# Last group's rows picked by expert number, part of them gathered during the slot loop, tail weighting and norm moved to ScalarE

## The diff under test

For the last group, `pick[0]` and `pick[1]` stand for the token's lower and higher expert number instead of its first and second choice. GpSimd waits until `b_Y` shows that the slot tiles of all experts below the last are stored (a count worked out in `tables` and read into a register), then gathers the lower expert's rows of the first 12 token tiles; the others wait for all stores, as before. So that the count of `b_Y` stands for a landed store, the output scaling of the last group waits for the store two half tiles back instead of four. The parts of `LAST` are cut anew, ScalarE weights both rows and applies the norm, VectorE works on whole parts, the token power step of tile 15 comes later, and the output of the last group is stored by part.

```diff
-    LAST = ((0, 4), (4, 8), (8, 12), (12, 14), (14, 16))
+    LAST = ((0, 2), (2, 6), (6, 10), (10, 14), (14, 16))
+    LOWER_FIRST = 12
+    R_BEHIND = 2
...
@@ sync
-            for i in range(NT):
+            for i in range(GT):
                 sp.wait_ge(c_x, NT + i + 1)
                 sp.dma_start(out_t[:, i, :], X[:, i, :]).then_inc(s_out, 16)
+            for k, (lo, hi) in enumerate(LAST):
+                sp.wait_ge(c_x, NT + GT + k + 1)
+                sp.dma_start(out_t[:, GT + lo:GT + hi, :], X[:, GT + lo:GT + hi, :]).then_inc(s_out, 16)
...
@@ gpsimd
-                        if 1 <= t <= GT:
+                        if 1 <= t <= GT - f:
                             token_rstd(GT * G + t - 1)
...
-                    for t in range(GT):
-                        gather_last(t)
-                        if t >= TB and t % TB == 2:
-                            last_rstd(t // TB - 1)
-                    for k in range(GQ - 1, len(LAST)):
-                        last_rstd(k)
+                    lower_rows_there()
+                    for t in range(LOWER_FIRST):
+                        gather_last(t, 0)
+                    token_rstd(GT * G + GT - 1)
+                    all_rows_there()
+                    for k in range(len(LAST) + 1):
+                        if k < len(LAST):
+                            for t in range(*LAST[k]):
+                                if t >= LOWER_FIRST:
+                                    gather_last(t, 0)
+                                gather_last(t, 1)
+                        if k > 0:
+                            last_rstd(k - 1)
+            def lower_rows_there():
+                pool.wait_ge(r_pos, 4)
+                scaled = pool.value_load(lowered[0:1, 0:1], min_val=2 * 3 * NJ + R_BEHIND,
+                                         max_val=2 * 4 * NJ + R_BEHIND)
+                pool.wait_ge(b_Y, scaled)
+                pool.tensor_tensor(sumgb[:, :], sumgb[:, :], sumgb[:, :], ALU.mult)
+            def all_rows_there():
+                for r in range(R_Y):
+                    pool.wait_ge(st_y[r], 16 * uses(4 * NP, r, R_Y))
+            def gather_last(t, k):
+                pool.indirect_dma_start((yA3, yB3)[k][:, t], None, slots_out[1],
+                                        bass.IndirectOffsetOnAxis(pos[:, 1, k, t:t + 1], 0)
+                                        ).then_inc(g_y3[last_part(t)], 16)
             def last_rstd(k):
                 pool.wait_ge(c_mv, 3 * GT + k + 1)
                 ts = slice(*LAST[k])
-                pool.tensor_tensor(ars3[:, ts], ave3[:, ts], nhalf[:, 0:LAST[k][1] - LAST[k][0]], ALU.pow
-                                   ).then_inc(c_rs, 1)
+                step(pool.tensor_tensor(ars3[:, ts], ave3[:, ts], nhalf[:, 0:LAST[k][1] - LAST[k][0]], ALU.pow))
+                pool.tensor_tensor(anr3[:, ts], anr3[:, ts], ars3[:, ts], ALU.mult).then_inc(c_rs, 1)
...
@@ vector, choose(O): the last group's pick by expert number
+                if O // GO == 3:
+                    dve.wait_ge(r_m, O + 1)
+                    step(dve.tensor_tensor(gt[:, :, :, :], m01[:, :, :].unsqueeze(2).to_broadcast([P, TO, E, E]),
+                                           before[:, :, :].unsqueeze(1).to_broadcast([P, TO, E, E]), ALU.mult))
+                    step(dve.tensor_reduce(lga[:, :, :], gt[:, :, :, :], AX.X, ALU.add))
+                    for k in range(2):
+                        last = dve.scalar_tensor_tensor(out=pick[:, k, ts], in0=lga[:, :, :], scalar=float(k),
+                                                        in1=m01[:, :, :], op0=ALU.is_equal, op1=ALU.mult)
+                    step(last)
+                    return
...
@@ vector, tables(G)
+                if G == 3:
+                    dve.tensor_scalar(lowered[:, :], first[:, E - 1:E], 2.0, float(2 * 3 * NJ + R_BEHIND),
+                                      ALU.mult, ALU.add)
...
@@ vector, the tail
-                    for k in range(len(LAST)):
-                        last_sums(k)
-                        last_outs(k)
+                    token_out(i0 + GT - 1)
+                    for k in range(len(LAST) + 1):
+                        if k < len(LAST):
+                            last_sums(k)
+                        if k > 0:
+                            last_outs(k - 1)
             def last_sums(k):
...
+                lo, hi = LAST[k]
+                dve.wait_ge(c_ya, 3 * GT + k + 1)
+                step(dve.tensor_tensor(yA3[:, lo:hi], yA3[:, lo:hi], yB3[:, lo:hi], ALU.add))
...
+                dve.tensor_scalar(anr3[:, lo:hi], amv3[:, lo:hi, 0], -1.0, None, ALU.mult)
...
             def last_outs(k):
...
+                dve.wait_ge(c_nd, k + 1)
+                step(dve.tensor_tensor(yB3[:, lo:hi], yB3[:, lo:hi],
+                                       ong[:, :].unsqueeze(1).to_broadcast([P, hi - lo, D]), ALU.mult))
                 dve.wait_ge(r_xb[1], 2 * GQ)
...
+                dve.tensor_tensor(X[:, GT + lo:GT + hi, :], yB3[:, lo:hi], X[:, GT + lo:GT + hi, :],
+                                  ALU.add).then_inc(c_x, 1)
...
@@ scalar
-                wait(act, st_y[S % R_Y], 16 * (S // R_Y))
+                behind = S - R_BEHIND if S >= 2 * 3 * NJ + R_BEHIND else S - R_Y
+                wait(act, st_y[behind % R_Y], 16 * (behind // R_Y + 1))
...
-            def last_weighted(t):
...
+            def last_weighted(k):
+                lo, hi = LAST[k]
+                act.wait_ge(g_y3[k], 32 * (hi - lo))
                 act.wait_ge(r_gate, 4)
-                act.activation(yA3[:, t], yA3[:, t], ACT.Copy, scale=gate[:, 1, 0, t:t + 1]).then_inc(c_ya, 1)
+                for t in range(lo, hi):
+                    act.activation(yA3[:, t], yA3[:, t], ACT.Copy, scale=gate[:, 1, 0, t:t + 1])
+                    last = act.activation(yB3[:, t], yB3[:, t], ACT.Copy, scale=gate[:, 1, 1, t:t + 1])
+                last.then_inc(c_ya, 1)
+            def last_normed(k):
+                act.wait_ge(c_rs, 3 * GT + k + 1)
+                for t in range(*LAST[k]):
+                    last = act.activation(yB3[:, t], yA3[:, t], ACT.Identity, bias=anr3[:, t:t + 1],
+                                          scale=ars3[:, t:t + 1])
+                last.then_inc(c_nd, 1)
...
                 if f == 1:
-                    for t in range(GT):
-                        last_weighted(t)
+                    for r in range(R_Y):
+                        act.wait_ge(st_y[r], 16 * uses(4 * NP, r, R_Y))
+                    for r in range(R_BEHIND):
+                        act.activation(capn[:, r:r + 1], identf[:, 0:1], ACT.Copy).then_inc(b_Y, 1)
+                    for k in range(len(LAST) + 1):
+                        if k < len(LAST):
+                            last_weighted(k)
+                        if k > 0:
+                            last_normed(k - 1)
```

More of the change, by code:

```diff
@@ L139, in macaron_kernel @@
         ars3 = at_kb(58, [GT])
+        anr3 = at_kb(59, [GT])
         yA1 = at_kb(85, [R_C, D])
@@ L246, in macaron_kernel @@
         rtab = sb("rtab", [P, 2, NJ], I32)
+        lowered = sb("lowered", [P, 1], I32)
         var = sb("var", [P, 2, 2])
@@ L279, in macaron_kernel @@
         (p_id, p_k, p_sent, p_m, p_ws, p_c, p_mx, p_mt, p_md, p_mb, p_q, p_gam, p_w1g, p_w1h, p_w1l, p_w2h, p_w2l, p_wt, p_wtc,
-         p_g, p_gh, p_gl, p_rt, p_rc, p_rw, p_on) = (sem("p_" + n) for n in (
+         p_g, p_gh, p_gl, p_rt, p_rc, p_rw) = (sem("p_" + n) for n in (
             "identity", "constants", "rows_sent", "m", "less_row", "centred", "maxima", "maxima_T", "maxima_diag", "maxima_all", "q",
-            "gam", "w1g", "w1h", "w1l", "w2h", "w2l", "wt", "wtc", "g", "gh", "gl", "rt", "rc", "rw", "on"))
+            "gam", "w1g", "w1h", "w1l", "w2h", "w2l", "wt", "wtc", "g", "gh", "gl", "rt", "rc", "rw"))
         (r_mv, r_rs, r_nr, r_v2, r_r2, r_hh, r_hl, r_T, r_hT, r_L, r_lgd, r_ex, r_m, r_pre, r_cnt, r_sp, r_pad, r_tab,
@@ L293, in macaron_kernel @@
                 "std_row", "hid_psum", "relu_high", "relu_low", "out_psum", "out_scaled"))
-        (c_ya, c_acc, c_mv, c_rs, c_x) = (sem("c_" + n) for n in (
-            "first_weighted", "summed", "stats", "rstd", "x_updated"))
+        (c_ya, c_acc, c_mv, c_rs, c_x, c_nd) = (sem("c_" + n) for n in (
+            "first_weighted", "summed", "stats", "rstd", "x_updated", "normed"))
         (s_mv, s_rs, s_h, s_T, s_hTh, s_hTl) = (sem("o_" + n) for n in (
@@ L554, in _ @@
             mixture(1)
-            for i in range(NT):
+            for i in range(GT):
                 sp.wait_ge(c_x, NT + i + 1)
                 sp.dma_start(out_t[:, i, :], X[:, i, :]).then_inc(s_out, 16)
-            sp.wait_ge(s_out, 16 * NT)
+            for k, (lo, hi) in enumerate(LAST):
+                sp.wait_ge(c_x, NT + GT + k + 1)
+                sp.dma_start(out_t[:, GT + lo:GT + hi, :], X[:, GT + lo:GT + hi, :]).then_inc(s_out, 16)
+            sp.wait_ge(s_out, 16 * (GT + len(LAST)))
         @block.gpsimd
```

(31 more changed lines are left out.)

## The computation

```python
g = softmax(layer_norm(h, rn_g, rn_b) @ router_w.T)
top2_w, top2_idx = top_k(g, 2)
top2_w = top2_w / (sum(top2_w) + EPS_GATE)
hid = relu(layer_norm(h @ w1[e], ln_g, ln_b))       # for each expert e
expert_out = hid @ w2[e]
out = sum(expert_out[top2_idx] * top2_w)
x = x + 0.5 * layer_norm(out, on_g, on_b)
```

## Where the time went without the edit

| what | before |
|---|---|
| time, median of 3 runs (lowest to highest) | 1055.91 us (1055.68 to 1056.14) |
| the time of its execution (median; no separate one is listed for the profiled execution) / span of the profiled execution | 1055.91 us / 1051.4 us |
| TensorE matmul busy | 841.4 us, 80% |
| VectorE busy | 725.2 us, 69% |
| GpSimd busy | 561.5 us, 53% |
| ScalarE busy | 502.8 us, 48% |
| GpSimd in the chain that ended last | 16% |
| matmul busy in 980 to 990 us / 990 to 1000 us / after 1000 us | 9.82 / 0.83 / 0 us |

### Its profile

How to read it: one execution, slowest core, us unless ns; L and a number is a source line. 1 busy time by engine, 2 the same in 40 slices (tenths; PEclk the granted TensorE clock), 3 DMA queues, 4 the chain that set the end, 5 groups by cost and what they waited for, 6 DMA issues and landing times.

```text
span 1051.4 us, 26787 instructions
## 1 busy us (share of the span) xinstructions
PE 841.4 (80%) x8660; PEld 653.3 (62%) x8660; DVE 725.2 (69%) x2097; ACT 502.8 (48%) x950; POOL 561.5 (53%) x633
## 2 busy tenths in 40 slices
PE   2570499999999997888889889874999999999600
PEld 1460288887888785555546556553888888888500
DVE  5577677678788764589788865844776775777345
ACT  3563156433444563656666565432664333444311
POOL 4256232672456562687786475681326723555374
PEclk9975699999999998999999999986999999999855
DMA  9053574675666611112222112137346656665353
GB/s 315 22 176 109 134 180 100 183 191 160 142 157 161 147 62 39 45 33 55 51 52 52 32 47 53 54 128 186 95 111 179 193 140 164 166 159 152 110 151 110
DMA packets 191147, 126.06 MB, mean 120 GB/s; under 512 B 126374, under 2 KB 180906, under 8 KB 190634
## 3 DMA queue, kind: packets, MB, share of 16 engines
q1 hardware_dynamic: 177746, 89.72, 32.6%
q0 software_dynamic: 12288, 33.57, 10.7%
q10 hardware_dynamic: 984, 1.07, 0.3%
HBM read 50.89 MB, written 47.19 MB: 93 GB/s over the span
## 4 chain that ended last, share of the span: by engine, by line
PE 42%; POOL 16%; issue 14%; DVE 11%; DMA 6%; SPq 6%; ACT 5%; ACTq 0%; DVEq 0%; POOLq 0%
POOL slots_in L620 6%; PE banks L1950 4%; PE banks L1951 4%; PE banks L1952 4%; PE banks L1935 4%; PE banks L1936 4%; PE banks L1937 4%; POOL area L710 3%; PE banks L1911 2%; SPq L535 2%; DMA area<-slots_out,pos 2%; POOL area L757 2%; PE banks L1912 2%; PE banks L2040 2%; SPq L478 2%
## 5 line engine op out<-in xcount | busy, mean ns | idle before, releaser
L628 POOL TENSOR_TENSOR stds<-vare,expo 128x4 f32<-128x4 f32 x76 | 80.3, 1056 | 218.4 <-DVE vare L941 217.9
L1950 PE MATMUL banks<-w2all,area 128*128 x608 | 166.1, 273 | 4.0 <-DVE area L955 4.0
L1935 PE MATMUL banks<-area,w1h 128*128 128x256 f16 x608 | 166.9, 274 | 0.6 <-DVE area L955 0.6
L1936 PE MATMUL banks<-area,w1h 128*128 128x256 f16 x608 | 166.7, 274 | 0.0
L1937 PE MATMUL banks<-area,w1l 128*128 128x256 f16 x608 | 166.6, 274 | 0.0
L1951 PE MATMUL banks<-w2all,area 128*128 x608 | 165.7, 273 | 0.0
L1952 PE MATMUL banks<-w2all,area 128*128 x608 | 165.7, 273 | 0.0
L955 DVE SCALAR_TENSOR_TENSOR area<-banks,area 128x512 f16<-128x512 f32 x152 | 104.4, 687 | 66.0 <-ACT area L1491 65.9
L1491 ACT ACTIVATE area<-banks 128x512 f16<-128x512 f32 x152 | 89.8, 591 | 112.4 <-PE banks L1937 111.0
L620 POOL DMA_INDIRECT slots_in<-area,spos x96 | 101.9, 1061 | 52.6 <-issue 25.9
L757 POOL TENSOR_TENSOR area<-area 128x512 f16<-128x512 f32 x64 | 79.7, 1255 | 83.8 <-ACT area L1707 83.6
(11 more groups left out here) (279 smaller groups left out, 2203.9 us busy)
## 6 DMA issues: line engine op xcount, KB each, us to landing
area<-slots_in SPq DMA_DIRECT2D x76, 256.0 KB, 3.2
slots_out<-area SPq DMA_DIRECT2D x152, 128.0 KB
X<-in_L_attn_x_dram SPq DMA_DIRECT2D x8, 512.0 KB, 8.1
slots_in<-zrow SPq DMA_DIRECT2D x16, 256.0 KB, 2.5
area<-area SPq DMA_DIRECT2D x256, 16.0 KB
out_dram<-X SPq DMA_DIRECT2D x32, 128.0 KB, 2.6
area<-slots_in SPq DMA_TRANSPOSE x152
area<-in_L_ffn_w_dram SPq DMA_DIRECT2D x4, 512.0 KB, 12.9
```

The source lines that it names most:

```text
L1935: pe.matmul(o, w1h[c][m][:, bass.ds(e, 1), :], a[:, c], start=(c == 0), stop=False)
L1936: pe.matmul(o, w1h[c][m][:, bass.ds(e, 1), :], a[:, KC + c], start=False, stop=False)
L1950: pe.matmul(o, Rh[:, p % 2, k, rows], w2h[k][:, bass.ds(e, 1), :], start=(k == 0), stop=False)
```

## A guess before measuring

GpSimd's gather queue was taken to bound the tail: 20 late gathers from 995.7 end near 1028.5, the span near 1045.7, 5.7 us less. Predicted 1050.2 us, 8 times in 10 between 1046.2 and 1054.3.

## Timing with the edit

New time over old: 0.9925, so faster.

| what | before | after |
|---|---|---|
| time, median (lowest to highest) of 20 runs each | 1057.53 us (1051.55 to 1063.39) | 1049.20 us (1044.45 to 1055.68) |
| ratio to before, 95% interval | | 0.9925 (0.9903 to 0.9946) |
| the profiled execution: its time / its span | span 1051.4 us | 1048.70 us / 1046.9 us |
| start of the last output scaling on ScalarE, to the end of the span | 60.5 us | 52.7 us |
| start of the first to start of the last output scaling of the second mixture | 251.0 us | 251.6 us |

The ratio is a gain of 7.9 us (5.7 to 10.3 us), 1057.53 times 0.0075. The two spans differ by only 4.5 us because the second mixture began 2.7 us later in the profiled execution of the changed kernel (742.6 us against 739.9 us): among the profiled executions of this study that start lies anywhere from 739.9 to 749.8 us.

The account below looks back on a forecast made before the run.

Parts of the forecast that it names:

- GpSimd's queue bounds the tail: From 993.93 us on, GpSimd's queue of gathers bounds the tail: 11.00 us idle, then 32 gathers about 1.25 us apart.
- The lower experts' rows are there by the time GpSimd is free: At the slot loop's end: lower experts' last tile stored by 980 us, so the other 20 gathers start near 995.7.
- 20 gathers and three power steps in 32.8 us (995.7 to 1028.5 us): In GpSimd's tail: 20 gathers take 25 us, three power steps with multiplies and waits 7.5 us; last gather ends near 1028.5.
- 17.2 us behind the last gather (12.7 us and 4.5 us more): Last gather to span end: 12.7 us as before, plus 4.5 us for ScalarE's and VectorE's longer work and queues.
- The way to the other side, a stall of 0.6 us in each of 19 tiles: Last group's output scalings, waiting for the store two back, stall ScalarE and TensorE: 11.4 us lost, 1061.6 us; slower: 0.10.

## Afterwards

### Why the prediction held, and which of its terms were off

The forecast was 1050.2 us, 5.7 us faster; 1049.20 us were measured, and a gain of 7.9 us (5.7 to 10.3 us). That the time itself came within 1.0 us is in part luck: it was counted from 1055.91 us, the median of three runs, which lies 1.6 us below the median of twenty. The main cause is the early start of 12 of the 32 gathers of the last group: the last gather ends 36.8 us after the last output scaling begins instead of 47.8 us, 11.0 us earlier. With the early gathers kept and the tail of before put back, the kernel was 9.0 us faster than before (5.9 to 12.1 us); with the new tail kept and all 32 gathers put back behind the last store, it was 5.4 us slower (2.1 to 8.8 us).

- **GpSimd's queue bounds the tail: held up to the fourth of the five parts.** Most gathers keep the pace of 1.25 us, and the mean row is 1.0 us before and after. The Trainium skill, in Perfetto Trace Analysis (DMA Instruction — SWDGE), says that such a row ends when the descriptors are written, not when the data has moved. The trace agrees: the data of the fourth part was weighed from 1027.52 us on, 2.8 us after its last gather's row ended at 1024.70 us. The last four gathers are not what the end waited for: ScalarE had weighed their rows by 1034.51 us, and VectorE took them up at 1036.50 us, behind an earlier part.
- **The lower experts' rows are there by the time GpSimd is free: held.** The first early gather started 0.33 us after the last of GpSimd's earlier work, at 981.68 us; the forecast allowed 2 us for the register and the guard. So the other 20 gathers started 3.6 us after the last scaling began, against 3.1 us for the first gather of before: 0.5 us later, where the forecast had 1.8 us. The 12 gathers filled the wait almost exactly: GpSimd was through with them and its power step at 997.27 us, and the last store had landed by 997.04 us, when ScalarE's wait for it ended.
- **20 gathers and three power steps in 32.8 us (995.7 to 1028.5 us): 33.3 us measured (997.71 to 1030.98 us), but not by the terms named.** The agreement is in part luck. The three power steps with their multiplies and waits took 6.5 us beyond the gathers' pace, where 7.5 us were forecast: the multiply behind a power step took 0.2 us, not the 0.6 us estimated, and GpSimd waited 1.56 and 1.35 us for VectorE's statistics ahead of the first two power steps and not at all ahead of the third, where about 1 us each was forecast. In exchange two gathers were 0.48 and 0.75 us longer than 0.95 us, and the second of the 20 started 0.5 us late. Two readings of the forecast were off without weight: three power steps, not two, stood among the gathers before as well, and its terms add up to 0.15 us less for the start and 0.3 us less for this stretch than it wrote.
- **17.2 us behind the last gather (12.7 us and 4.5 us more): 15.9 us measured, the mis-sized term on the other side.** The 4.5 us were for all work added up to the last write of X, and that write did come 4.8 us later: it ended 11.7 us after the last gather, where it was 6.8 us before. What the forecast missed is that the span does not end on it. In all five traces the span ended 6.8 to 6.9 us after GpSimd's last operation, 0.2 us behind a DRAIN of 7.3 to 7.5 us in GpSimd's queue; the last store had landed 1.9 us before the end in the changed kernel and 4.0 us before it in the kernel before. GpSimd's last operation ended 9.1 us after the last gather instead of 5.9 us, and that is the 3.2 us. Of these, 2.8 us are the last part's sum, which waited behind the outputs of an earlier part on VectorE and started 5.5 us after the last gather instead of 2.8 us; the rest goes with the multiply of 0.7 us behind the last power step. The norm of the last part, its multiply and add on VectorE and its store come behind GpSimd's last operation and cost nothing here. No run moved GpSimd's last operation by itself.
- **The way to the other side, a stall of 0.6 us in each of 19 tiles: it did not come.** In the trace one scaling of the last group, the last of all, waited for a store, 1.12 us; with the same distance and no early gathers it waited 0.84 us for TensorE, as before. With the store distance of before put back, the second mixture from first to last scaling took 251.9 us, against 251.6 us. In the four traces of changed kernels this stretch is 251.6 to 252.4 us, against 251.0 us before; where these 0.6 to 1.4 us come from was not tried.

The sum, from the traces and from the last output scaling on: 0.5 us later start, and 33.3 us instead of 44.8 us from the first late gather to the end of the last, so 11.5 - 0.5 = 11.0 us earlier; then 3.2 us more behind it: 7.8 us. The forecast's 5.7 us fell short by 1.3 us at the start and 1.3 us behind the last gather, and was 0.5 us too fast between: 5.7 + 1.3 + 1.3 - 0.5 = 7.8 us.

15 us of gathers were moved and 11.0 us came back at the last gather. The rest went into 0.5 us of later start and 3.5 us more beside the gathers: 33.3 us less 20 x 1.25 us leaves 8.3 us, where before 44.8 us less 32 x 1.25 us left 4.8 us. In the new order 4 or 6 gathers stand between two power steps where 8 stood, and GpSimd reached two of its three power steps before VectorE's statistics were ready.

What of the new tail makes each of its 3.2 us was read from the traces and not tried change by change. Whether the full change or the kernel with the early gathers and the old tail is faster is open by the times, since their intervals overlap; from the last scaling on, the traces put the old tail 3.8 us ahead.

### What to carry to other kernels

When an in-order queue bounds a tail by its own pace, move issues of it ahead of the event that they all waited for, by finding the ones that need less than the whole event; here 12 issues of 1.25 us taken out of the tail brought 11.0 us. Moving work between engines pays only where it brings forward what the end waits for: the new tail gave work of VectorE to ScalarE, and GpSimd's last operation came 3.2 us later behind the last gather. Look for what the closing instructions wait for: here the end followed GpSimd's last operation and not the last store. Where single runs scatter by 10 us, compare stretches of the traces that begin at the same event.

### What the runs showed of the hardware

The span ended with GpSimd and not with the output store. Its closing DRAIN took 7.3 to 7.5 us in the five traces, and the span ended 6.8 to 6.9 us after the end of GpSimd's last operation in each, while the landing of the last store came 1.9 to 4.0 us before the end.

GpSimd's operations took longer where they began during one of VectorE's large two-input operations. The gather issued at 1018.76 us in the changed kernel took 1.43 us; VectorE's sum of 1024 elements a partition ran in the same stretch, from 1018.14 to 1019.37 us. The gather of 1021.74 us took 1.70 us beside two such operations (1021.41 to 1023.88 us), and the power step of 1034.29 us took 1.95 us beside two more (1034.11 to 1036.58 us); a gather alone took 0.95 us and the same power step 1.06 us at 1024.71 us. The gather of 1010.78 us, which began 0.11 us ahead of such a sum (1010.89 to 1012.12 us), kept its 0.95 us. VectorE's operations kept their 1.22 to 1.23 us. Beside the old tail's operations of 256 elements (0.48 us each) the longest gather was 1.27 us. The Trainium skill, in SBUF — State Buffer (Who interferes with whom), says that a VectorE instruction with two SBUF inputs contends with a GpSimd instruction that reads SBUF, for a read interface that the two share, and that issue order decides who waits. The durations agree with that; no run here separated it from another cause.
